# Layer 0 attention: the fp8 rounding kept in bfloat16 from end to end

### What does this kernel compute?

```python
def _div_clamp_fp8(x, scale):
    y = jnp.clip(x.astype(jnp.float32) / scale, -FP8_MAX, FP8_MAX)
    y = y.astype(jnp.bfloat16).astype(jnp.float32)
    return _fp8_roundtrip(y)                       # astype(float8_e4m3fn) and back

def _fp8_linear_pertensor(x, wq, w_scale, in_scale):
    xq = _div_clamp_fp8(x, in_scale)
    return jnp.einsum('bsi,oi->bso', xq * in_scale, wq) * w_scale

cat = jnp.concatenate([core, xout], axis=-1)       # core, xout: the two attentions
catq = _div_clamp_fp8(cat, proj_smooth)
return jnp.einsum('bsi,oi->bso', catq, wproj) * (proj_in_scale * proj_w_scale)
```

### What was edited?

The add of the rounding constant now writes its sum into the bfloat16 tile `yb` instead of the float32 tile `y`; the constant is the one that makes a bfloat16 sum lose the right bits (1.5 x 2^7 instead of 1.5 x 2^23). `y` and `x_in`, which ScalarE writes and the clamp reads, are bfloat16 tiles. `cat`, the matrices and everything else are as they were. For the input, the last operation of the rounding reads and writes bfloat16; in the loop it reads bfloat16 and writes the float32 `cat`.

```diff
+BF16_ROUND = 1.5 * 2.0 ** 7
 
 def fp8_round(nc, link, y, yb, step, out):
     link(nc.vector.tensor_scalar(yb, y, FP8_MAX, -FP8_MAX, ALU.min, ALU.max))
     link(nc.vector.tensor_scalar(step.bitcast(U16), yb.bitcast(U16), 0x7F80, None, ALU.bitwise_and))
-    link(nc.vector.tensor_scalar(step, step, 2.0 ** -6, ROUND * 2.0 ** -3, ALU.max, ALU.mult))
-    link(nc.vector.tensor_tensor(y, yb, step, ALU.add))
-    return nc.vector.tensor_tensor(out, y, step, ALU.subtract)
+    link(nc.vector.tensor_scalar(step, step, 2.0 ** -6, BF16_ROUND * 2.0 ** -3, ALU.max, ALU.mult))
+    link(nc.vector.tensor_tensor(yb, yb, step, ALU.add))
+    return nc.vector.tensor_tensor(out, yb, step, ALU.subtract)
...
-            x_in = st.sb("x_in", [P, len(LIN), KD, T])
+            x_in = st.sb("x_in", [P, len(LIN), KD, T], BF16)
...
-            y, cat = st.sb("y", [P, 2 * HP, P]), st.sb("cat", [P, DEPTH, 2 * HP, P])
+            y, cat = st.sb("y", [P, 2 * HP, P], BF16), st.sb("cat", [P, DEPTH, 2 * HP, P])
```

### What did one profiled run look like?

One profiled execution on the slowest core, in us unless ns is written; L12 is line 12 of the kernel. 1 busy time (PEld: TensorE's weight loads), 2 busy tenths in 40 slices (PEclk: granted clock), 3 DMA queues, 4 the chain that ended last, 5 costly groups with the idle time before them and its releaser, 6 DMA issues. The chain is left out here.

```text
span 735.1 us, 9712 instructions; the slowest of 8 cores (725.9 to 735.1 us)
## 1 busy us (share of the span) xinstructions
PE 549.7 (75%) x3192; PEld 387.7 (53%) x3192; DVE 493.1 (67%) x1168; ACT 382.9 (52%) x862; POOL 43.8 (6%) x69
## 2 busy tenths in 40 slices
PE   1699999976879988998877569968777734395633
PEld 1588888853557767887754347512222222254511
DVE  5578888852378997987846622478888728548286
ACT  6487777741534387546532211579999912023121
POOL 1122222201000000000010000100000000000000
PEclk9999999976989999999997659955555556589865
DMA  8302223107944346334211052149999840000000
GB/s 250 137 1 87 87 87 128 46 1 185 259 134 125 108 129 201 101 116 144 60 50 37 1 215 33 44 84 158 157 150 164 141 100 31 0 1 1 0 0 15
DMA packets 103074, 69.23 MB, mean 94 GB/s; under 512 B 72976, under 2 KB 98672, under 8 KB 101872
## 3 DMA queue, kind: packets, MB, share of 16 engines
q1 hardware_dynamic: 103024, 68.62, 36.4%
HBM read 51.57 MB, written 0.26 MB: 71 GB/s over the span
## 5 line engine op out<-in xcount | busy, mean ns | idle before, releaser
L1985 DVE TENSOR_REDUCE l2x_top<-l2x_ps_s 128x1 f32<-128x512 f32 (+1 forms) x96 | 80.6, 866 | 26.6 <-PE l2x_ps_s L1927 25.6
L1960 ACT ACTIVATE l2x_r<-l2x_ps_s,l2x_shift,l2x_q_scale 128x512 int16<-128x512 f32 (+1 forms) x96 | 87.1, 914 | 3.5 <-ACT l2x_shift L1969 0.3
L1927 PE MATMUL l2x_ps_s<-KT,l2x_QT 64*128 64x512 bf16 x128 | 68.4, 612 | 27.3 <-ACT l2x_r L1960 23.8
L1121 PE MATMUL l0f_ps_y<-l0f_down,l0f_hid 128*128 128x256 f32 (+1 forms) x188 | 52.5, 403 | 14.2 <-DVE l0f_hid L1154 13.7
L315 PE MATMUL l0x_ps<-l0x_w_buf,l0x_xs 128*128 128x256 f32 (+1 forms) x256 | 51.2, 344 | 10.4 <-ACT l0x_xs L444 9.0
L1109 PE MATMUL l0f_ps_g<-HT,l0f_up 128*128 128x256 f32 (+1 forms) x188 | 49.7, 388 | 3.2 <-PEq L992 3.2
L315 PEld LDWEIGHTS l0x_ps<-l0x_w_buf,l0x_xs 128*128 128x128 f32 x256 | 41.4, 200 | 16.6 <-issue 6.3
L1109 PE MATMUL l0f_ps_u<-HT,l0f_up 128*128 128x256 f32 (+1 forms) x188 | 49.0, 384 | 0.0
L1121 PEld LDWEIGHTS l0f_ps_y<-l0f_down,l0f_hid 128*128 128x128 f32 (+1 forms) x188 | 33.4, 195 | 23.0 <-DVE l0f_hid L1154 17.5
L382 ACT ACTIVATE l0x_normal<-l0x_ps,l0x_shift,l0x_rstd 128x128 f32<-128x128 f32 x96 | 37.0, 455 | 15.5 <-DVE l0x_shift L467 15.5
L1927 PEld LDWEIGHTS l2x_ps_s<-KT,l2x_QT 64*128 64x128 bf16 x128 | 10.5, 106 | 62.2 <-ACT l2x_r L1960 58.1
(11 more groups left out here) (471 smaller groups left out, 1156.7 us busy)
## 6 DMA issues: line engine op xcount, KB each, us to landing
l0f_up<-in_l0f_up SPq DMA_DIRECT2D x23, 512.0 KB, 4.3
l0x_w_buf<-in_l_w SPq DMA_DIRECT2D x8, 1024.0 KB, 6.6
l0f_down<-in_l0f_down SPq DMA_DIRECT2D x23, 256.0 KB, 4.5
l0x_p_buf<-in_l_p SPq DMA_DIRECT2D x8, 512.0 KB, 8.0
l3x_wo<-in_l3x_o SPq DMA_DIRECT2D x1, 2048.0 KB, 12.5
CT<-in_ctxT SPq DMA_DIRECT2D x1, 1792.0 KB, 20.0
l1f_up<-in_l1f_upT SPq DMA_DIRECT2D x1, 1024.0 KB, 10.9
l1f_up<-in_l1f_gateT SPq DMA_DIRECT2D x1, 1024.0 KB, 13.2
```

Source lines behind the costliest of these rows:

```text
L1121: ins = nc.tensor.matmul(ps_y[:, n, :], hid[0:r, s, n * P:(n + 1) * P], down[0:r, i % RING, j, :], start=(b == 0 and n == 0), stop=(b == N ...
L1927: ins = nc.tensor.matmul(bank_of(bank, width)[:, c:c + L2_BANK], QT[rows, h // PAIR, n * P:(n + 1) * P], KT[rows, h // PAIR, first + c:fir ...
L1960: nc.scalar.activation(r[:, m % TURNS_OUT, first:first + width], bank_of(bank, width), ACT.Exp, scale=q_scale[:, n, h:h + 1], bias=shift[: ...
L1985: nc.vector.tensor_reduce(top[:, m % DEPTH, k:k + 1], bank_of(bank, width), AX.X, ALU.max).then_inc(topped, 1)
```

### How fast was the old version?

| what | value |
| --- | --- |
| time, median of 3 runs | 735.19 us (734.46 to 755.25) |
| the profiled execution's own time | 737.09 us |
| its span on the slowest core, which is shown | 735.1 us |
| spans of the 8 cores | 725.9 to 735.1 us, mean granted TensorE clock 0.818 to 0.826 |
| busy: TensorE, VectorE, ScalarE, GpSimd | 549.7, 493.1, 382.9, 43.8 us |
| layer 0 attention within the span | from the start to about 167 us |
| fp8 roundings of the input, of the loop | 4 and 16 |
| waits of TensorE between 20 and 170 us for the rounded loop data (`cat`) | 1.9 us, once, ahead of the last unit's projection out |

### Faster or slower?

New time over old: 0.9937, so faster.

The changed kernel takes 730.41 us (median of 6 runs), against 735.19 us of the kernel before. Run against run on the same chip the ratio is 0.9937, with a 95% interval of 0.9919 to 0.9955: 4.6 us less, between 3.3 and 6.0 (0.63% of 735.19 us).

The account below looks back on a forecast made before the run. TensorE was taken to limit the loop, so nothing counted there. Input preparation 2.1 us plus the last unit's 0.13 and 0.2 us made about 2.5 us, forecast 732.6 us, range 729.5 to 735.6.

Parts of the forecast that it names:

- the four roundings of the input: Preparation of the four input copies, where TensorE waits: 0.53 us won for each rounding, 2.1 us for four.
- counted nothing for the loop: In the loop TensorE is busy for all of a 20 us window, VectorE for 16.28 us: no gain counted.
- The add and the subtract would take 494 ns, the middle of two bounds: Input roundings: add and subtract, 693 ns each before, fall to 494 ns, between bounds of 693 and 294 ns.
- The rule of the Trainium skill: Two-input operations double their rate when every tensor is 16-bit and dense; by it the sum would be about 3 us.
- Shorter roundings in the loop only give VectorE more idle time: In the loop TensorE is the limit, so shorter VectorE roundings there were counted as nothing.
- The projection out of the last unit would start 0.33 us earlier: Last unit, projection out waits for the rounding: 0.13 us of the clamp and 0.2 us of the add won.
- A shifted wait could let TensorE's clock fall for another stretch, for 3.4 us: Slower case: another low-clock stretch like that at 140 to 160 us, only 0.7 us won: 737.9 us; no chance given.
- the lower bound for the add and the subtract: Input roundings: add and subtract at 294 ns, a 16-bit operation's time; the bounds give 0.5 and 3.7 us for four.

### Why the time fell by 4.6 us, not by 2.6

The kernel gained 4.6 us (3.3 to 6.0), and the prediction had 2.6 (its terms add up to 2.5). The main cause is the one that it named: the four roundings of the input stand between two ScalarE steps, with TensorE waiting for the result, and each became 0.67 us shorter (clamp 428 to 295 ns, add 693 to 426, subtract 692 to 424), 2.7 us for four. The projection behind them started at 21.90 instead of 24.57 us, and with the input's roundings alone in bfloat16 the kernel took 0.9957 (0.9934 to 0.9981) of the time before.

The step that failed is the one that counted nothing for the loop beyond the last unit's projection out: the end of the loop gave 0.4 us ahead of the last turn (TensorE's transposition of the last unit's heads) and 0.7 us by the clock of the last projection. Besides, the price of the add and the subtract was too high. The steps one by one:

- *The add and the subtract would take 494 ns, the middle of two bounds.* Too high: 426 and 424 ns, so that the start gave 2.7 us where 2.1 had been predicted. The rule of the Trainium skill ("VectorE: DVE Perf Modes", "What auto-detection actually checks"), which the prediction mentioned but did not use, says that a two-input operation doubles its rate when all tensors are 16-bit and dense. The trace agrees on when: 426 ns with three bfloat16 tensors, and 692 ns where the output is float32. The duration fell to 0.61 of what it was, not to half.
- *Shorter roundings in the loop only give VectorE more idle time.* Right within the loop: the units follow 7.89 us apart, before and after, with TensorE busy all along. Wrong at its end. In VectorE's order the rounding stands ahead of the statistics of a later unit, and the last unit has no next projection to hide that chain: TensorE's wait ahead of the last turn fell from 1.40 to 1.00 us. With the loop's rounding alone in bfloat16 that 0.40 us appears on all eight cores. This term was missing.
- *The projection out of the last unit would start 0.33 us earlier.* Right in kind: its wait fell from 1.89 to 1.49 us, 0.40.
- *A shifted wait could let TensorE's clock fall for another stretch, for 3.4 us.* The clock did matter, with the other sign. Behind the wait of 1.89 us the granted clock fell from 1.00 to 0.50 during the last projection, and its eight products took 2.41 to 3.17 us instead of 1.99 on seven of eight cores; behind 1.49 us or less they took 1.99 us on all. That is 0.67 us in the mean of the cores (the excess over 1.99 us, summed over eight cores, is 5.33 us). It belongs to the wait: with one more VectorE operation of 0.42 us ahead of the last rounding the wait was long again (1.87 to 1.95 us), and the products were slow on five of eight cores. This term was missing too. The stretch at the lower clock from which the 3.4 us were taken lies at the end of the loop; it was there on all eight cores before and on seven of eight after.

The sum of what the rows show is 2.7 + 0.4 + 0.4 + 0.7 = 4.2 us; the layer's end moved by 4.6 us in the median of the cores (164.92 to 160.36 us) and by 4.7 in their mean. Cut into parts, the mean has 2.7 us at the start, 0.4 from there to the last turn, 1.0 from the last turn to the last projection and 0.7 behind that. Of the 1.0 us, 0.4 is the shorter wait. The other 0.6 is not shown to come from the change: two profiles of the kernel before differ by 0.5 us in this part, and with the loop's rounding alone in bfloat16 it was as long as before (13.85 and 13.82 us) although the wait in it was 0.4 us shorter. In this part TensorE runs for a first stretch at the lower clock, whose length varies from core to core (in the changed kernel the eight products of the last unit but two took 1.99 to 3.78 us). What sets that length stays open.

The measured 730.4 us lies in the predicted range of 729.5 to 735.6, but by luck in part: with the lower bound for the add and the subtract the prediction's own terms reach 3.7 + 0.3 us, about 731 us, and for the rest of the range it named nothing. Behind layer 0 nothing was gained or lost that the spread of the cores would show.

### What carries over to other kernels?

An engine that is never the limit inside a loop can still set what lies ahead of the loop and its tail (2.7 and 0.8 us here, and 0.7 more by the clock): price the prologue, the first and the last unit by themselves, and look at which of its operations stand ahead of the chain that TensorE waits for in the engine's program order. A wait that becomes shorter may be worth more than its length, if TensorE's clock falls behind it. And on the two-input VectorE operations of this kernel a conversion to bfloat16 paid only where the output was bfloat16 too: the loop's subtract into float32 kept its 692 ns.

### What else the runs showed of the hardware

The granted clock, 2.4 or 1.2 GHz, went with a difference of 0.4 us in one wait: on 0 of 16 cores it fell during the last products behind 1.41 to 1.49 us, on 20 of 32 behind 1.87 to 1.95 us. At 1.2 GHz throughout, eight products of 1.99 us would take 3.98; the slow ones took 2.41 to 3.33, so they ran in part at either level. Which of the 32 it was goes with a first stretch at the lower clock, two units earlier: where the products of the last unit but two took between 2.81 and 3.47 us, the last ones were slow on 16 of 16 cores.

With the clamp faster, ScalarE is nearly the limit of the input's preparation: it idles 0.27 us of each 1.97 us, so, as an estimate from these two numbers, a still shorter rounding could give at most about 0.3 us for each copy.

GpSimd's root on 128x3 elements took 898 ns in the mean before and 852 ns after; in the loop before it ran for 0.95 to 0.97 us when it met the clamp that reads float32 at work, and 0.85 us beside the bfloat16 clamp. With only the input's roundings in bfloat16 the longer ones stay, with only the loop's they are gone. What the two engines share was not tested, and no wait of TensorE within the loop hung on it.
